# Attention on one core: squares in place in PSUM, one score tensor, powers and half of the clips on GpSimd

## The edit

The score tensor `scp` is one instead of two, and the remainder `rem` is two instead of one; ScalarE squares the remainder in place in PSUM, and `sq` is gone. GpSimd makes all powers of two (`pw2`) and the level clips of tile 0 of each pair; VectorE keeps those of tile 1. VectorE rounds 10 of 16 tiles instead of 8. The order of instructions on TensorE, ScalarE and VectorE changes, and GpSimd's loads of the next head are spread over the steps of an iteration.

```diff
@@ -838,14 +838,13 @@
             lev = [sb6(f"lev{k}", [P, 2, N], F16) for k in range(2)]
             halv = [sb6(f"halv{k}", [P, 2, N], F16) for k in range(2)]
             pw2 = [sb6(f"pw2{k}", [P, 2, N], I16) for k in range(2)]
-            sq = [sb6(f"sq{k}", [P, N], F32) for k in range(2)]
             ex = [sb6(f"ex{k}", [P, 2, N], F32) for k in range(2)]
             esum = [sb6(f"esum{k}", [P, 2, 2], F32) for k in range(2)]
             rat = [sb6(f"rat{k}", [P, 2, N], U16) for k in range(2)]
             rmu = [sb6(f"rmu{k}", [P, 2, N], BF16) for k in range(2)]
             trb = [sb6(f"trb{k}", [P, 2 * TPB, P], BF16) for k in range(2)]
-            scp = [ps6(f"scp{k}", [P, N]) for k in range(2)]
-            rem = ps6("rem", [P, N])
+            scp = ps6("scp", [P, N])
+            rem = [ps6(f"rem{k}", [P, N]) for k in range(2)]
             avp = [ps6(f"avp{k}", [P, TPB, HD]) for k in range(2)]
             s_ld = [sem6(f"s2_loaded{k}") for k in range(2)]
             s_vl = [sem6(f"s2_v_loaded{k}") for k in range(2)]
@@ -854,6 +853,7 @@
             s_a = sem6("s2_levels_rounded")
             s_ad = sem6("s2_levels_rounded_by_vector")
             s_lev = sem6("s2_levels")
+            s_lp = sem6("s2_levels_by_gpsimd")
             s_hv = sem6("s2_halvings")
             s_p = sem6("s2_powers")
             s_rm = sem6("s2_remainders")
@@ -897,7 +897,7 @@
 
 
             LVL, HLV, POW, REM, EXP_, LOG, RATIO, BITS, TRN, WGT, SUM, COPY = 1, 1, 1, 2, 2, 3, 3, 4, 4, 5, 6, 7
-            ON_VECTOR = [2 * n + 1 for n in range(GRP)]
+            ON_VECTOR = sorted([2 * n + 1 for n in range(GRP)] + [4, 12])
             NV = len(ON_VECTOR)
 
             def wait_rounded(eng, i, n, lag, t):
@@ -945,21 +945,65 @@
                     def put_v(u, bh):
                         g.dma_start(vst[u][:, :, :].rearrange("p a d -> p (a d)"),
                                     v_scr[ds(bh, 1), :, :].rearrange("a p x -> p (a x)")).then_inc(s_vl[u], 16)
+
+                    def power(i, n, lag, t):
+                        m = (n - lag) % 2
+                        g.wait_ge(s_hv, pair(i, n, lag) + 1)
+
+                        wait_from(g, s_e, tile(i, n, lag, t) - 3)
+                        g.sem_inc(s_seen, 1)
+                        g.tensor_scalar(pw2[m][:, t, :], halv[m][:, t, :], -128.0, 128.0 * (127 + 1024), ALU.mult,
+                                        ALU.add).then_inc(s_p, 1)
+
+                    def levels(i, n):
+                        m = n % 2
+
+                        wait_rounded(g, i, n, 0, 1)
+                        wait_rounded(g, i, n, 0, 0)
+                        wait_from(g, s_rm, tile(i, n, 0, 0) - 3)
+                        g.sem_inc(s_seen, 1)
+                        g.tensor_scalar(lev[m][:, 0, :], a16[m][:, 0, :], s(CAP), LEVELS, ALU.max, ALU.min).then_inc(s_lp, 1)
+
+                    def step(i, n, on, first, last):
+                        if on(POW + 1):
+
+                            g.wait_ge(s_lev, pair(i, n, LVL) + 1)
+                            power(i, n, POW + 1, 1)
+                        if on(POW):
+                            power(i, n, POW, 0)
+                        if on(0):
+                            levels(i, n)
+                        if n == 1 and not first:
+                            g.wait_ge(s_sc, i * (2 * GRP))
+                            put_qk(1, i * 2 + 1)
+                            g.wait_ge(s_lp, i * GRP)
+                            put_bias(1, i * 2 + 1)
+                        if n == 2 and not first:
+                            g.wait_ge(s_av, i * GRP - HP)
+                            put_v(0, i * 2)
+                        if n == 5 and not last:
+                            g.wait_ge(s_sc, i * (2 * GRP) + TPB)
+                            put_qk(0, i * 2 + 2)
+                            g.wait_ge(s_lp, i * GRP + HP)
+                            put_bias(0, i * 2 + 2)
+                        if n == 6 and not first:
+                            g.wait_ge(s_av, i * GRP)
+                            put_v(1, i * 2 + 1)
                     for u in range(2):
                         put_qk(u, u)
                         put_bias(u, u)
                         put_v(u, u)
-                    with g.Fori(1, BH // 2) as i:
-                        for u in range(2):
-
-                            g.wait_ge(s_sc, i * (2 * GRP) + (u - 1) * TPB)
-                            put_qk(u, i * 2 + u)
-
-                            g.wait_ge(s_lev, i * GRP + (u - 1) * HP)
-                            put_bias(u, i * 2 + u)
-
-                            g.wait_ge(s_av, i * GRP + (u - 1) * HP)
-                            put_v(u, i * 2 + u)
+                    for n in range(GRP):
+                        step(0, n, lambda lag, n=n: n >= lag, True, False)
+                    with g.Fori(1, ITER - 1) as i:
+                        for n in range(GRP):
+                            step(i, n, lambda lag: True, False, False)
+                    for n in range(GRP):
+                        step(ITER - 1, n, lambda lag: True, False, True)
+                    g.wait_ge(s_lev, pair(ITER, 0, LVL) + 1)
+                    power(ITER, 0, POW + 1, 1)
+                    power(ITER, 0, POW, 0)
+                    power(ITER, 1, POW + 1, 1)
 
                 @block.tensor
                 def _(pe):
@@ -968,11 +1012,11 @@
                         if t == 0:
                             pe.wait_ge(s_hv, pair(i, n, REM) + 1)
 
-                        wait_from(pe, s_sq, tile(i, n, REM, t))
+                        wait_from(pe, s_e, tile(i, n, REM, t) - 1)
                         for c in range(2):
                             cs = slice(c * 512, (c + 1) * 512)
-                            pe.matmul(rem[:, cs], ident16[:, :], lev[m % 2][:, t, cs], start=True, stop=False)
-                            ins = pe.matmul(rem[:, cs], mident[:, :], halv[m % 2][:, t, cs], start=False, stop=True)
+                            pe.matmul(rem[t][:, cs], ident16[:, :], lev[m % 2][:, t, cs], start=True, stop=False)
+                            ins = pe.matmul(rem[t][:, cs], mident[:, :], halv[m % 2][:, t, cs], start=False, stop=True)
                         ins.then_inc(s_rm, 1)
 
                     def scores(i, n, t):
@@ -980,9 +1024,12 @@
                         if q == 0:
                             pe.wait_ge(s_ld[u], i * 16 + 16)
 
-                        wait_rounded(pe, i, n, 1, t)
+                        if t:
+                            wait_rounded(pe, i, n, 0, 0)
+                        else:
+                            wait_rounded(pe, i, n, 1, 1)
                         for c in range(2):
-                            ins = pe.matmul(scp[t][:, c * 512:(c + 1) * 512], stage[u][:, 0, q * P:(q + 1) * P],
+                            ins = pe.matmul(scp[:, c * 512:(c + 1) * 512], stage[u][:, 0, q * P:(q + 1) * P],
                                             stage[u][:, 1, c * 512:(c + 1) * 512], start=True, stop=True)
                         ins.then_inc(s_sc, 1)
 
@@ -1005,30 +1052,28 @@
                             remainder(i, n, 0)
                         if on(0):
                             scores(i, n, 0)
-                            scores(i, n, 1)
                         if on(REM):
                             remainder(i, n, 1)
                         if on(SUM):
                             weighted(i, n)
+                        if on(0):
+                            scores(i, n, 1)
                     pipelined(step, pe, SUM)
 
                 @block.scalar
                 def _(act):
                     def square(i, n, t):
                         act.wait_ge(s_rm, tile(i, n, REM, t) + 1)
-
-                        wait_from(act, s_e, tile(i, n, REM, t) - 1)
-
-                        act.activation(sq[t][:, :], rem[:, :], ACT.Square, scale=-1.0, bias=s(SQB)).then_inc(s_sq, 1)
+                        act.activation(rem[t][:, :], rem[t][:, :], ACT.Square, scale=-1.0, bias=s(SQB)).then_inc(s_sq, 1)
 
                     def rounded(i, n, t):
                         u, q = divmod(2 * n + t, TPB)
-                        if q < 2:
+                        if q < 3:
                             act.wait_ge(s_nb, i * 2 + u + 1)
                         act.wait_ge(s_sc, tile(i, n, 0, t) + 1)
 
-                        wait_from(act, s_lev, pair(i, n, 0) - 1)
-                        act.activation(a16[n % 2][:, t, :], scp[t][:, :], ACT.Identity, scale=s(C_ATT),
+                        wait_from(act, s_lp, pair(i, n, 0) - 1)
+                        act.activation(a16[n % 2][:, t, :], scp[:, :], ACT.Identity, scale=s(C_ATT),
                                        bias=nbst[u][:, q:q + 1]).then_inc(s_a, 1)
 
                     def step(i, n, on):
@@ -1040,13 +1085,12 @@
                             act.activation(ex[m][:, t, :], ex[m][:, t, :], ACT.Ln, scale=esum[m][:, 1, t:t + 1]).then_inc(s_ln, 1)
```

(30 more changed lines are left out.)

## The program it belongs to

```python
def _int_exp(x_int, sf):
    ln2 = -0.6931
    n = 30.0
    x0_int = jnp.floor(ln2 / sf)
    x_int = jnp.maximum(x_int, n * x0_int)
    qf = jnp.floor(x_int / x0_int)
    r = x_int - x0_int * qf
    exp_int, exp_sf = _int_polynomial(r, sf)     # z = r * (r + b_int) + c_int
    exp_int = jnp.maximum(jnp.floor(exp_int * 2.0 ** (n - qf)), 0.0)
    return (exp_int, exp_sf / 2.0 ** n)

def log_int_softmax(x, sf, bits=BITS_S):
    x_int = x / sf
    x_int = x_int - x_int.max(axis=-1, keepdims=True)
    exp_int, _ = _int_exp(x_int, sf)
    exp_sum = exp_int.sum(axis=-1, keepdims=True)
    ratio = jnp.where(exp_int > 0.0, exp_sum / jnp.maximum(exp_int, 1.0), BIG)
    softmax_out = jnp.round(ratio)
    rounds = round_ln(jnp.maximum(softmax_out, 1.0))
    qlog = jnp.clip(rounds, 0.0, 2.0 ** bits - 1.0)
    return jnp.where(rounds >= 2.0 ** bits, 0.0, 2.0 ** (-qlog))
...
attn = jnp.einsum('bhnd,bhmd->bhnm', q, k) * attn_scale
attn, a_scale = fq_act(attn)
attn = log_int_softmax(attn, a_scale)
out = jnp.einsum('bhnm,bhmd->bhnd', attn, v)
```

## Baseline

| | before |
|---|---|
| time, median of 3 (lowest to highest) | 5329.33 us (5329.15 to 5329.56) |
| profiled execution: time, span | 5326.92 us, 5325.3 us |
| TensorE matmul busy | 4159.9 us (78%) |
| VectorE busy | 4551.3 us (85%) |
| ScalarE busy | 3508.9 us (66%) |
| GpSimd busy | 758.0 us (14%) |

### One profiled run, no edit

How to read it: one execution, slowest core, us unless ns; L and a number is a source line. 1 busy time by engine, 2 the same in 40 slices (tenths; PEclk the granted TensorE clock), 3 DMA queues, 4 the chain that set the end, 5 groups by cost and what they waited for, 6 DMA issues and landing times. The chain is left out here.

```text
span 5325.3 us, 72768 instructions
## 1 busy us (share of the span) xinstructions
PE 4159.9 (78%) x17358; PEld 1681.6 (32%) x17359; DVE 4551.3 (85%) x9026; ACT 3508.9 (66%) x3635; POOL 758.0 (14%) x821
## 2 busy tenths in 40 slices
PE   3376788788688888888888888888888435799999
PEld 1122111111122222222222222222222115686678
DVE  6853999999899999999999999999999875535555
ACT  2155444444499999999999999999999422111111
POOL 4000222222100000000000000000000000530045
PEclk9975555555555555555555555555555555899999
DMA  3012000000033333333333333333333206222233
GB/s 55 6 30 44 7 7 7 7 7 7 5 78 78 75 79 76 76 79 75 78 79 75 78 78 75 78 77 77 78 75 78 45 0 188 73 64 77 77 97 99
DMA packets 914556, 324.95 MB, mean 61 GB/s; under 512 B 829110, under 2 KB 900960, under 8 KB 914208
## 3 DMA queue, kind: packets, MB, share of 16 engines
q1 hardware_dynamic: 893000, 283.40, 22.4%
q0 software_dynamic: 21504, 40.93, 3.1%
HBM read 61.52 MB, written 61.36 MB: 23 GB/s over the span
## 5 line engine op out<-in xcount | busy, mean ns | idle before, releaser
L974 PE MATMUL rem<-lev,ident 128*128 128x512 f16 x1536 | 952.2, 620 | 443.2 <-ACT sq L1022 442.5
L1078 DVE SCALAR_TENSOR_TENSOR ex<-sq,sc,pw 128x1024 f32<-128x1024 f32 x768 | 982.8, 1280 | 40.7 <-ACT sq L1022 21.2
L975 PE MATMUL rem<-halv,mident 128*128 128x512 f16 x1536 | 973.4, 634 | 0.0
L1040 ACT ACTIVATE ex<-ex,esum 128x1024 f32<-128x1024 f32 x768 | 876.7, 1142 | 0.0
L1022 ACT ACTIVATE sq<-rem,sc 128x1024 f32<-128x1024 f32 x768 | 847.6, 1104 | 8.1 <-PE rem L975 8.1
L1054 ACT ACTIVATE rat<-ex 128x2048 uint16<-128x2048 f32 x384 | 733.7, 1911 | 19.6
L985 PE MATMUL scp<-st 16*128 16x512 f16 x1536 | 723.1, 622 | 27.0 <-DMA st<-qk_scr 26.5
L713 ACT ACTIVATE dab<-sdf 128x1024 f32<-128x1024 f32 x384 | 393.2, 1024 | 511.6 <-PE sdf L691 511.6
L739 DVE CUSTOM_DVE_ANT_0 sums<-sps,dab 128x512 f32<-128x512 f32 x768 | 509.9, 716 | 20.1 <-ACT dab L713 20.1
L974 PEld LDWEIGHTS rem<-lev,ident 128*128 128x128 f16 x1536 | 195.6, 127 | 1039.2 <-ACT sq L1022 767.8
L1068 DVE TENSOR_SCALAR a<-scp,sc,nbst 128x1024 int16<-128x1024 f32 x384 | 513.8, 1338 | 5.5 <-PE scp L985 5.5
(11 more groups left out here) (273 smaller groups left out, 5645.1 us busy)
## 6 DMA issues: line engine op xcount, KB each, us to landing
xs_scr<-zero SPq DMA_DIRECT2D x17, 768.0 KB, 6.7
xr<-xs_scr SPq DMA_DIRECT2D x136, 96.0 KB, 2.0
ys_scr<-yo SPq DMA_DIRECT2D x136, 96.0 KB, 1.6
qk_scr<-qk SPq DMA_DIRECT2D x128, 48.0 KB, 1.7
st<-qk_scr SPq DMA_DIRECT2D x96, 64.0 KB, 2.0
st<-qk_scr POOLq DMA_DIRECT2D x96, 64.0 KB, 2.3
trb<-rmu SPq DMA_TRANSPOSE x384, 3.7
x_scr<-xT SPq DMA_DIRECT2D x16, 384.0 KB, 3.5
```

What stands on the lines that cost most here:

```text
L974: pe.matmul(rem[:, cs], ident16[:, :], lev[m % 2][:, t, cs], start=True, stop=False)
L975: ins = pe.matmul(rem[:, cs], mident[:, :], halv[m % 2][:, t, cs], start=False, stop=True)
L1040: act.activation(ex[m][:, t, :], ex[m][:, t, :], ACT.Ln, scale=esum[m][:, 1, t:t + 1]).then_inc(s_ln, 1)
L1078: v.scalar_tensor_tensor(out=ex[m][:, t, :], in0=sq[t][:, :], scalar=s(KAPPA), in1=pw2[m][:, t, :].bitcast(BF16), op0=ALU.add, op1=ALU.mul ...
```

## On the chip

New time over old: 1.0014, so close to no change.

| | before | changed |
|---|---|---|
| time, median of 20 runs (lowest to highest) | 5329.44 us (5326.16 to 5330.89) | 5336.16 us (5333.67 to 5340.93) |
| ratio, 95% interval | | 1.0014 (1.0008 to 1.0021) |
| span of the profiled execution | 5325.3 us | 5332.1 us |

The change makes the kernel 0.14% slower, about 7 us. The first lines are of the changed kernel's page: busy time of each engine over the whole program.

The account below looks back on a forecast made before the run. The prediction took ScalarE to bound the kernel before and after: 0.27 us saved in each of 384 pairs, 104 us off 5329, gives 5225 us; plus 10 for uneven pairs, 5235 us, range 5190 to 5330.

Parts of the forecast that it names:

- I estimate about 1.0 us each: Attention stage, GpSimd: each of three 1024-element passes a pair takes about 1.0 us, 3 to 3.5 us a pair.
- The prediction's case for a loss: Attention pairs: GpSimd passes over 2 us each hold VectorE up, pair 7.5 us, kernel 5471 us; slower given 0.17.
- may cost it 0.2 us: VectorE in each attention pair: spill from GpSimd's passes may cost 0.2 us, still inside VectorE's slack.
- the double buffers should absorb most of it: Attention loop: buffers absorb most of the unevenness, every fourth pair having 1.25 us more VectorE work; 10 us added.
- the forecast without the 10 us for uneven pairs: Whole kernel: 104 us off 5329, so 5225 us, before 10 us is added for uneven pairs.
- ScalarE was the fullest engine before: Attention stage: ScalarE bounds the kernel, busy 1886 of 1900 us, with VectorE right behind at 1877.
- The squares cost no more in PSUM: ScalarE in each attention pair: a square written to PSUM instead of SBUF was taken to cost the same.
- The exponential did not get dearer by reading PSUM: VectorE in each attention pair: exponentials reading PSUM perhaps add 0.1 us.
- The single score tensor: TensorE, about 6.0 us a pair, keeps some slack though one score tensor strings both tiles' scores and roundings together.

## Afterwards

### Why the prediction was wrong

The forecast was 5235 us (5190 to 5330), faster; measured were 5336.16 us, 0.14% slower. Of the 101 us between the two, 45 are the length of GpSimd's clip and 56 are missing with a short pass in its place too, most of them because pairs are uneven.

**Main cause.** GpSimd's level clip takes 3.7 us instead of the 1 us assumed, and it gives VectorE back the time that VectorE was to be spared. With the clip of half the tiles on GpSimd, two of VectorE's passes per pair of tiles, the one that makes the number of halvings and the one that takes the ratio's bits, rose from 0.81 to 1.16 us and from 0.69 to 0.99: 0.66 us a pair. Added up by the trace's means, VectorE's instructions of a pair are 7.91 us before and 7.89 after, and VectorE, busy 1893 of 1900 us, set the pace. With the clips back on VectorE the two passes returned to 0.81 and 0.69 us and the kernel took 5301.28 us; with GpSimd's clip replaced by a multiply-and-add of the same shape it took 5291.46 us, 45 us less than with the clip and 37 us less than before the change. The 0.66 us a pair are 250 us over 384 pairs, but only 45 came back, since ScalarE, with its waits, sets the pace once VectorE has room.

**The step that failed: "I estimate about 1.0 us each" for GpSimd's passes.** The estimate came from a cast of 1536 elements in 1.46 us. It held for the powers (1.08 us) and failed for the clip: 3.74 us. Run alone, with VectorE idle, max and min took 3.62 to 3.70 us and multiply and add 1.04 to 1.12 us on the same tiles. The prediction's case for a loss had GpSimd's passes at over 2 us each and VectorE held up by them; that is the way it went, but for one pass of three, and its 5471 us were far too many. GpSimd was not the bound even so (1651 of 1900 us busy); the long clip acted mostly (0.35 of the 0.53 us that it added a pair) through its place in the order, since the power behind it then began beside VectorE's pass on the halvings.

**The step on what GpSimd's passes cost VectorE: "may cost it 0.2 us".** It was 0.66 us a pair. With the short pass in place of the clip 0.13 us remained, so the term was right for the passes as assumed and wrong for those built. On what clashes, the Trainium skill, "SBUF — State Buffer", section "Who interferes with whom", says that a VectorE instruction in a 2-port mode, or with two inputs in SBUF against a GpSimd instruction that reads SBUF, contends for one shared pair of ports, and one with at most one SBUF input outside those modes does not. The runs agree for the exponential: with one input in PSUM, a power that began 0.3 us into it took 1.03 to 1.05 us, and with both inputs in SBUF again 1.74 to 1.87 us, and the kernel took 5582.88 us. The page also says that whoever starts first holds the pair for the whole instruction; there this trace differs and decides. Inside a 3.7 us clip two 16-bit VectorE passes kept their 0.67 and 0.48 us, although the first has the size and nearly the speed (0.67 beside 0.69 us) of the ratio's-bits pass that was stretched; only that one, begun 0.4 to 0.8 us into the clip, was held, to an end 1.65 to 1.67 us after the clip's start.

**The step on uneven pairs: "the double buffers should absorb most of it", 10 us.** It was mis-sized by about 50 us, and this alone would have kept a kernel with short passes from 5235 us. In every fourth pair VectorE has 1.25 us more to do, the number of halvings comes late, TensorE's remainders too, and ScalarE waits 0.5 us for one. In the kernel with the short pass that wait came 64 times in 256 pairs. Each put the start of ScalarE's next square off by 0.63 us, 1.72 us after the rounding before it instead of 1.09, so 96 x 0.63 = 60 us in all, of the 66 us between 5291 and 5225, the forecast without the 10 us for uneven pairs. Putting the two extra roundings in neighbouring pairs, with no other change, made that kernel 34 us slower (5325.73 us), with a wait of up to 1.6 us. Another place for the extra rounding in VectorE's order, behind the pass on the halvings, was not tried, so how much of the 60 us the order could save is open.

**What held.** ScalarE was the fullest engine before (1886 of 1900 us), and its trace shows no wait on another engine from 2300 to 4100 us. The squares cost no more in PSUM: 1.08 us instead of 1.10. The exponential did not get dearer by reading PSUM: 1.27 us instead of 1.28, where 0.1 us a pair was allowed. The single score tensor and the squares in place cost nothing measurable while all pairs are alike: with powers and clips on VectorE and 8 of 16 roundings there, the new structure took 5326.36 us (0.9987 to 1.0006 of before).

### What to carry to other kernels

Price a pass for another engine by a row with the same operation, not by one with the same size only: on GpSimd max and min took about 3.5 times as long as multiply and add. Then place it: in a saturated engine's order, ask which of its passes begins just after the new one does, and what a late pass pushes beside it. When work is shared unevenly between two full engines, the pair with the extra piece can start a wait on the other engine; look for that wait rather than add up averages.

### What the runs showed of the hardware

- GpSimd's two-operation pass over 128x1024 16-bit elements took 3.62 to 3.70 us with max and min and 1.04 to 1.12 us with multiply and add, from int16 or float16 alike.
- In the kernels whose exponential reads one input from PSUM, a VectorE 16-bit pass that began 0.1 to 0.8 us into a GpSimd pass ended 1.58 to 1.67 us after that pass's start, whether GpSimd's pass lasted 1.05 or 3.70 us; passes that began 0.85 us or more into one ran at their usual speed.
- A VectorE instruction with two inputs in SBUF kept its own 1.27 us beside GpSimd's passes but lengthened those that began 0.3 to 0.4 us into it, from 1.04 us to between 1.74 and 1.87 us (powers) and from 1.05 to 1.75 us (the multiply-and-add pass). A power that began 0.9 to 1.0 us ahead of it kept its 1.04 us.
